# Four cross-attention layers on one core: another order for the first slots, and a last slot of its own

## The chip, the cores and the metric

The kernel runs on one core of one Trainium2 chip. The metric is the device time of one execution, in microseconds (us). Before the change it is 3528.97 us, the median of three runs (3528.64 to 3531.61).

Five engines run side by side, each with its own instruction stream: TensorE (PE in the profile) multiplies matrices and writes its results into PSUM, VectorE (DVE) and ScalarE (ACT) work on tiles of SBUF and PSUM, GpSimd (POOL) on tiles of SBUF, and SyncE (SP) issues DMAs. An engine executes its own instructions in the order in which they are written; engines wait for each other by semaphores.

## The reference

Four attention layers follow one another. x has 4 batches of 512 queries with 256 channels, the context 4 batches of 1024 keys with 512 channels. Layers 0, 2 and 3 are:

```python
q = x @ Wq; k = ctx @ Wk; v = ctx @ Wv          # 16 heads of 64
logits = q @ k.T / 8 + col_bias                 # col_bias: 4 key columns get -20 * (1 - mask)
x = softmax(logits) @ v @ Wo + bo + x
```

Layer 1 first scales x by its root mean square, and has 16 query heads of 16 on 4 key heads, without a bias. Everything is float32.

## The kernel before, in words

A float32 product is made from float16 halves: each operand is split into a high part (a float16 copy) and a low part (what is left of it), and three matmuls are summed. So the context, x, the weights, keys, queries and outputs are all split before they are used: ACT makes the high part (`ctx_h`, `w_h`, `k_h`, `q_h`, `o_h`), DVE or POOL the low part (`ctx_l` and so on). `x` is split by POOL.

The work is cut into 112 pairs p (two heads of one batch in layers 0, 2 and 3; a group of heads of one batch in layer 1). Slot s runs the scores and exponentials of pair s; beside them it projects keys and queries of pair s + 2 and values of pair s + 1, takes the row maxima of pair s + 1 (`maxima`: eight pieces u of two matmuls, each with two DVE instructions behind them), and ends pair s - 1: second half of P V, sums, reciprocals, output projection, and the addition to x. Slots -2 and -1 only prepare, slot 112 only ends pair 111. The order in each slot is written out by hand, once for each engine (`wide_slot`, `turned_slot`, `group_slot`). The two PSUM banks of `ps_j` are handed out in the order of `bank_users`; `take` waits until the bank's earlier user has been read.

What the change touches at the start: eight matmuls (`bias_matrix`, L1041) spread the bias of the marked columns into a tile, and ACT copies them out (`bias_out`, L1420); the maxima of piece u need copy u. They need `ext_k`, which DVE builds in five instructions (`token_rows`, steps 0 to 4, L1684 to L1692) from `iota` and the tokens. Before these DVE runs nine small instructions on the masks and tokens (L1794 to L1802, called the first constants below). The context comes in eight pieces n of 128 x 2048; four of them are staged in `pt` and `acc`, so that a later load waits for the low part of an earlier piece. DVE makes the low parts of pieces 0, 1, 4 and 5 (L1643), POOL those of 2, 3, 6 and 7 (L651).

What it touches at the end: in a slot, POOL adds the eight exponential tiles of a pair into `acc` (seven additions, `add`, L674). ACT and POOL split that sum (L1347, L678), PE sums it over partitions (L1008), ACT copies it out (L1356), DVE takes reciprocals of two halves of 256 columns (L1767), POOL multiplies (`normalize`, L695), ACT and POOL split the product (L1391, L700), PE projects it in two chunks c (`project_out`, L799), and DVE adds each to x (`add_out`, L1775). P V runs in two halves of four tiles (`attend`, L988): ACT copies the first out, DVE adds the second (L1758). On POOL `normalize(s - 1)` stands behind additions 1 to 3 of pair s, and on PE the output of pair s - 1 and the first half of P V of pair s stand ahead of score block 3.

## Time and profile before

| | |
|---|---|
| median of three runs | 3528.97 us |
| the profiled execution, whole / its span | 3528.61 us / 3526.7 us |
| PE busy | 3377.4 us, 96% of the span |
| DVE / ACT / POOL busy | 2338.4 / 1756.9 / 2197.3 us |
| granted PE clock, mean | 0.991 |

A timeline row gives start, duration, engine, line, operation and tile, and in brackets how long the engine had been idle and what released it. Times run from the first instruction of the span. A matmul's rows overlap the next ones: their starts are further apart or closer than their durations say. PE is busy nearly everywhere, except in the first 100 us and in the last 40.

### The profile page before, as it was taken

What the parts mean: (1) busy time and instruction counts of PE and PEld (TensorE: products, weight loads), DVE (VectorE), ACT (ScalarE), POOL (GpSimd) and SP (SyncE); (2) the same over time, 40 slices, a digit from 0 to 9 for tenths busy, and PEclk for the clock granted to TensorE, in tenths of its full rate; (3) what the DMA queues carried; (4) which work ended last, traced back from release to release, by engine and by line L of the source; (5) the groups of instructions that cost most, each with busy time, mean ns of one, the idle gap of its engine ahead of it and who ended that gap; (6) DMA issues with size and microseconds to landing.
All of it is one profiled execution on the core that took longest, in us unless ns stands there. A gap on an engine that the chain in (4) does not pass through costs nothing.

```text
span 3526.7 us, 70148 instructions
## 1 busy us (share of the span) xinstructions
PE 3377.4 (96%) x27432; PEld 1537.2 (44%) x27432; DVE 2338.4 (66%) x4440; ACT 1756.9 (50%) x2230; POOL 2197.3 (62%) x1057
## 2 busy tenths in 40 slices
PE   5999999999997888889999999999999999999997
PEld 2444444444442322234444444444444444444442
DVE  6666666666656788856666666666666666666663
ACT  4444444444445677764444444444544444444443
POOL 4877777767650000028776777777887777777766
PEclk8999999999999999999999999999999999999998
DMA  4000000000000000000000000000000000000000
GB/s 143 10 10 10 1 10 10 9 3 9 6 10 11 8 12 17 17 1 10 10 9 3 10 10 1 10 10 10 1 10 10 9 3 10 10 4 7 3 1 25
DMA packets 50161, 42.09 MB, mean 12 GB/s; under 512 B 4912, under 2 KB 42160, under 8 KB 49840
## 3 DMA queue, kind: packets, MB, share of 16 engines
q1 hardware_dynamic: 49840, 37.62, 3.6%
q8 instruction: 225, 3.69, 0.4%
q14 instruction: 96, 0.79, 0.1%
HBM read 32.36 MB, written 2.10 MB: 10 GB/s over the span
## 4 chain that ended last, share of the span: by engine, by line
PE 89%; ACT 3%; POOL 3%; DVE 3%; issue 2%; DMA 0%; POOLq 0%; ACTq 0%; DVEq 0%
PE ps_j L799 38%; PE ps_j L988 19%; PE ps_st L948 13%; PE ps_sm L882 6%; PE ps_st L933 3%; PE ps_j L975 3%; POOL acc L674 2%; ACT pt L1340 2%; PE ps_sm L962 2%; PE ps_j L1008 1%; PE ps_st L882 1%; PE ps_j L891 1%; PE ps_j L1024 0%; PE ps_j L999 0%; DVE nmg L1720 0%
## 5 line engine op out<-in xcount | busy, mean ns | idle before, releaser
L674 POOL TENSOR_TENSOR acc<-acc,pt 128x1024 f32<-128x1024 f32 x576 | 1380.0, 2396 | 559.6 <-ACT pt L1340 516.7
L1340 ACT ACTIVATE pt<-ps_st 128x1024 f32<-128x1024 f32 x768 | 742.6, 1019 | 544.0 <-PE ps_st L948 532.2
L988 PE MATMUL ps_j<-pt,v 128*64 128x512 f32 x3072 | 704.4, 600 | 2.1 <-DVE q_l L1635 1.3
L1730 DVE CUSTOM_DVE_ANT_0 ps_sm<-ps_sm,bias_m,nmx 128x512 f32<-128x512 f32 x666 | 480.4, 757 | 274.6 <-PE ps_j L882 229.5
L799 PE MATMUL ps_j<-w_h,ctx_h 128*128 128x128 f16 x3072 | 532.0, 220 | 0.5 <-DVE x L1775 0.5
L799 PE MATMUL ps_j<-w_l,ctx_h 128*128 128x128 f16 x3072 | 531.0, 219 | 0.0
L799 PE MATMUL ps_j<-w_h,ctx_l 128*128 128x128 f16 x3072 | 530.9, 219 | 0.0
L1730 DVE CUSTOM_DVE_ANT_0 ps_sm<-ps_sm,bias_m 128x512 f32<-128x512 f32 x486 | 334.6, 707 | 178.3 <-PE ps_j L882 165.4
L988 PEld LDWEIGHTS ps_j<-pt,v 128*64 128x64 f32 x3072 | 204.8, 137 | 415.6 <-issue 374.7
L695 POOL TENSOR_TENSOR o_un<-o_un,rinv 128x512 f32<-128x512 f32 x112 | 141.9, 1267 | 376.9 <-ACT rinv L1352 292.3
L1767 DVE RECIPROCAL rinv<-rinv 128x256 f32<-128x256 f32 x192 | 334.5, 1745 | 18.2 <-ACT rinv L1356 8.6
L1720 DVE TENSOR_REDUCE nmg<-ps_st 128x2 f32<-128x1024 f32 x248 | 296.0, 1218 | 45.3 <-PE ps_st L882 43.9
L799 PEld LDWEIGHTS ps_j<-w_h,ctx_h 128*128 128x128 f16 x3072 | 300.9, 98 | 53.5 <-issue 40.8
L799 PE MATMUL ps_j<-ctx_h,w_h 128*128 128x512 f16 x800 | 306.7, 383 | 16.8 <-DVE w_l L1635 12.5
L882 PE MATMUL ps_sm<-k_h,q_h 64*128 64x512 f16 x1160 | 295.2, 381 | 20.1 <-DVE nmx L1730 17.3
L1340 ACT ACTIVATE pt<-ps_sm 128x1024 f32<-128x1024 f32 x256 | 261.3, 1021 | 102.4 <-PE ps_sm L962 102.2
L799 PEld LDWEIGHTS ps_j<-w_l,ctx_h 128*128 128x128 f16 x3072 | 301.2, 98 | 10.7
L799 PE MATMUL ps_j<-ctx_l,w_h 128*128 128x512 f16 x800 | 305.7, 382 | 0.0
L799 PE MATMUL ps_j<-ctx_h,w_l 128*128 128x512 f16 x800 | 305.2, 382 | 0.0
L799 PEld LDWEIGHTS ps_j<-w_h,ctx_l 128*128 128x128 f16 x3072 | 301.2, 98 | 0.0
L948 PE MATMUL ps_st<-q_h,k_h 64*128 64x512 f16 x1488 | 282.4, 376 | 0.0
L948 PE MATMUL ps_st<-q_h,k_l 64*128 64x512 f16 x1488 | 282.3, 376 | 0.0
(164 smaller groups left out, 5292.1 us busy)
## 6 DMA issues: line engine op xcount, KB each, us to landing
w_raw<-wk SPq DMA_DIRECT2D x25, 256.0 KB, 2.7
pt<-ctx_t SPq DMA_DIRECT2D x6, 1024.0 KB, 7.8
w_raw<-wv SPq DMA_DIRECT2D x24, 256.0 KB, 3.7
wo_raw<-wo SPq DMA_DIRECT2D x28, 128.0 KB, 2.1
w_raw<-wq SPq DMA_DIRECT2D x24, 128.0 KB, 2.9
k_h<-k_l SPq DMA_DIRECT2D x72, 32.0 KB, 2.0
x<-x_t SPq DMA_DIRECT2D x4, 512.0 KB, 8.3
acc<-ctx_t SPq DMA_DIRECT2D x2, 1024.0 KB, 8.1
```

What stands on the lines that cost most here:

```text
L674: G.tensor_tensor(total, first, pt[:, n % RING, :], ALU.add).then_inc(s_acc, 1)
L695: G.tensor_tensor(o, o, rinv[:], ALU.mult).then_inc(s_o, 1)
L799: done = MM(dst, l, r, start=first and i == 0, stop=last and i == n - 1)
L882: last = MM(dst[h], queries_in(p, tile)[d, t * P:(t + 1) * P], k_h[d, r, half * HALF:(half + 1) * HALF], start=True, stop=True)
L933: MM(ps_st[:, j % 2, j // 2, :], ext_k[rows, buf, kt * P:(kt + 1) * P], ext_q[rows, p % 2, :], start=True, stop=False)
L948: last = MM(ps_st[:, side, h, :], k[d, r, keys], q[d, r, :], start=False, stop=n == 2)
L975: last = MM(bank("pv", p)[rows, :], values_of(p)[:, kt, g * GV:(g + 1) * GV], pt[:, (units(p) + 2 * kt + h // 2) % RING, h % 2 * TQ:(h % 2 ...
L988: last = MM(dst[h * HD:(h + 1) * HD, :], values_of(p)[:, kt, h * HD:(h + 1) * HD], pt[:, (units(p) + kt) % RING, h * TQ:(h + 1) * TQ], sta ...
L1340: A(pt[:, n % RING, :], src.rearrange("p h q -> p (h q)"), ACT.Exp).then_inc(s_exp, 1)
L1720: V.tensor_reduce(nmg[:, half, t, 2 * tile:2 * tile + 2], maxima_in(p, u), AX_X, ALU.max, negate=True).then_inc(s_max, 1)
L1730: last = V.tensor_tensor_reduce(out=src, in0=src, in1=bias_m[:, t, half * HALF:(half + 1) * HALF], scale=-1.0, scalar=nmx[:, 0, t, h:h + 1 ...
L1767: V.reciprocal(r, r).then_inc(s_rinv, 1)
```

## The change

**First slots.** Five of the nine constant loads (tokens, masks, flags, iota, norm_w) move from SP's queue to ACT's, ahead of ACT's first copy, and get a semaphore of their own (`s_early`); SP loads context piece 1 ahead of x. DVE runs the first constants at once, ahead of the low parts of context piece 0 and of the first weights. ACT's wait for the constants moves from behind its third instruction to its first bias copy. Of the eight bias matmuls and copies, two stay in slot -2, and six move between the maxima of slot -1 (on ACT, between its copies). The low parts of context pieces 4 and 5 move from DVE to POOL, which then makes 2 to 7. ACT's copy of piece 4 moves from slot -1 to the end of slot -2.

DVE's first instructions before (`order` of the streams; ctx_l is a low part of the context, w_l of the weights, tok_f to bias_q are the first constants, y_rms to ext_k the five steps):

```order
L1643 TENSOR_TENSOR ctx_l<-pt,ctx_h 128x4x512
L1635 SCALAR_TENSOR_TENSOR w_l<-w_raw,w_h 128x1280
L1794 TENSOR_SCALAR norm_w_sb<-norm_w_sb 128x2
...
L1802 TENSOR_TENSOR bias_q<-sq 128x512
L1643 TENSOR_TENSOR ctx_l<-pt,ctx_h 128x4x512
L1635 SCALAR_TENSOR_TENSOR k_l<-ps_j,k_h 128x512
L1684 TENSOR_SCALAR y_rms<-iota_sb,tok_f 128x1024
```

And now:

```order
L1915 TENSOR_SCALAR norm_w_sb<-norm_w_sb 128x2
...
L1923 TENSOR_TENSOR bias_q<-sq 128x512
L1766 TENSOR_TENSOR ctx_l<-pt,ctx_h 128x4x512
L1758 SCALAR_TENSOR_TENSOR w_l<-w_raw,w_h 128x1280
L1766 TENSOR_TENSOR ctx_l<-pt,ctx_h 128x4x512
L1758 SCALAR_TENSOR_TENSOR k_l<-ps_j,k_h 128x512
L1807 TENSOR_SCALAR y_rms<-iota_sb,tok_f 128x1024
```

The first constants now stand ahead of the low parts of context piece 0 and of the weights, for which PE's first matmul waits.

PE's order around the first maxima (`ps_sm<-k_h,q_h`), before:

```order
L1041 MATMUL ps_j<-ext_k,bias_q 128x512 x8
L882 MATMUL ps_sm<-k_h,q_h 128x512 x4
L799 MATMUL ps_j<-ctx_h,w_h 128x512
```

And now:

```order
L1080 MATMUL ps_j<-ext_k,bias_q 128x512 x2
L921 MATMUL ps_sm<-k_h,q_h 128x512 x2
L1080 MATMUL ps_j<-ext_k,bias_q 128x512
L921 MATMUL ps_sm<-k_h,q_h 128x512 x2
L1080 MATMUL ps_j<-ext_k,bias_q 128x512
L838 MATMUL ps_j<-ctx_h,w_h 128x512
```

Two bias matmuls stand ahead of the first maxima instead of eight; the others follow one by one.

**Last slot.** Slot 111 gets an order of its own (`last_slot` on each engine), and slot 112 is gone. PE runs all score blocks of pair 111 and its P V ahead of the output projection of pair 110; P V of all eight tiles is accumulated in one bank (`ps_sm[:, 0]`) instead of two halves. The seven additions move from POOL to DVE (`last_add`); the sum isn't split, but summed by PE as float32 (`last_sums`, into `ps_sm[:, 1]`). DVE takes reciprocals from PSUM and multiplies, in two halves of 256 columns; ACT and POOL (first half) or DVE (second half) split each half, PE projects it, DVE adds both chunks to x, and each chunk of the last batch leaves by a DMA of its own.

PE's order behind the sums of pair 110 (`L1008` before) in slot 111, before: a score block (L933, L948), output of pair 110, P V, score block, output, P V, sums:

```order
L1008 MATMUL ps_j<-sq,ones_h_sb 64x512 x4
L933 MATMUL ps_st<-ext_q,ext_k 128x512 x4
...
L799 MATMUL ps_j<-o_h,wo_h 128x512
...
L988 MATMUL ps_j<-pt,v 64x512 x8
L933 MATMUL ps_st<-ext_q,ext_k 128x512 x4
...
L988 MATMUL ps_j<-pt,v 64x512 x8
L1008 MATMUL ps_j<-sq,ones_h_sb 64x512 x4
L799 MATMUL ps_j<-o_h,wo_h 128x512
```

And now:

```order
L1047 MATMUL ps_j<-sq,ones_h_sb 64x512 x4
L1291 MATMUL ps_sm<-pt,v 64x512 x4
L972 MATMUL ps_st<-ext_q,ext_k 128x512 x4
...
L972 MATMUL ps_st<-ext_q,ext_k 128x512 x4
...
L1291 MATMUL ps_sm<-pt,v 64x512 x6
L1298 MATMUL ps_sm<-acc,ones_sb 64x512 x2
L1291 MATMUL ps_sm<-pt,v 64x512 x2
L838 MATMUL ps_j<-o_h,wo_h 128x512
```

The outputs of pair 110 now stand behind everything of pair 111 but its own output.

The diff, cut to its core:

```diff
 # bank_users
-    for s in range(-2, N + 1):
+    for s in range(-2, N):
+        if s == N - 1:
+            then("pvb", s - 1, 0)
+            then("sum", s - 1, 1)
+            then("out0", s - 1, 0)
+            then("out1", s - 1, 1)
+            continue
 # SP
             load_ctx(0)
             load_w(0)
+            load_ctx(1)
             load_x(0)
-            for dst, name in ((flags[:], "flags"), (iota[:], "iota"), (tok_i, "tokens"), (mask_t, "masks"),
-                              (norm_w[:], "norm_w"), (bo[:], "bo"), (ident[:], "ident"), (sel[:], "sel"),
-                              (unit[:], "unit")):
+            for dst, name in ((ident[:], "ident"), (bo[:], "bo"), (sel[:], "sel"), (unit[:], "unit")):
                 sp.dma_start(dst, a[name]).then_inc(s_const, 16)
-            load_ctx(1)
...
+            for c in range(CQ):
+                sp.wait_ge(s_x, 2 * (N - 1) + c + 1)
+                sp.dma_start(of_batch(x_out, B - 1)[:, c], of_batch(x32, B - 1)[:, c]).then_inc(s_done, 16)
 # POOL
-                    context_lo(6)
-                    context_lo(7)
+                    for n in range(4, 8):
+                        context_lo(n)
+            def last_slot():
+                q = N - 2
+                sums_lo(q)
+                normalize(q)
+                output_lo(q)
+                first = slice(0, TQ // 2)
+                pool.wait_ge(s_end_o_h, 1)
+                G.tensor_tensor(o_l[:, first], o_un[:, (N - 1) % 2, first], o_h[:, first], ALU.subtract
+                                ).then_inc(s_end_o_l0, 1)
 # PE
                 def score_block(i):
                     peak()
+                    if s == -1 and i < 3:
+                        bias_matrix(2 * i + 2)
...
+                    if s == -1 and i < 3:
+                        bias_matrix(2 * i + 3)
+            def last_attend(*tiles):
+                p = N - 1
+                for kt in tiles:
+                    pe.wait_ge(s_exp, units(p) + kt + 1)
+                    pe.wait_ge(s_v_sb, values_before(p) + 1 + kt // 4)
+                    for h in range(2):
+                        last = MM(end_pv[h * HD:(h + 1) * HD, :], values_of(p)[:, kt, h * HD:(h + 1) * HD],
+                                  pt[:, (units(p) + kt) % RING, h * TQ:(h + 1) * TQ], start=kt == 0, stop=kt == KT - 1)
+                    last.then_inc(s_end_pv, 1)
+            def last_slot():
+                p = N - 1
...
+                attend(p - 1, 1)
...
+                sums(p - 1)
+                last_attend(0, 1)
...
+                last_attend(4, 5, 6)
+                last_sums()
+                last_attend(7)
+                project_out(p - 1, 0)
+                project_out(p - 1, 1)
+                for half, ready in enumerate((s_end_o_l0, s_end_o_l1)):
+                    cols = slice(half * (TQ // 2), (half + 1) * (TQ // 2))
+                    pe.wait_ge(ready, 1)
+                    for c in range(CQ):
...
+                        done = products(end_out[:, c, cols], [(wo_h[:, cc], wo_l[:, cc], o_h[:, cols], o_l[:, cols])])
 # ACT
+            for dst, name in ((tok_i, "tokens"), (mask_t, "masks"), (flags[:], "flags"), (iota[:], "iota"),
+                              (norm_w[:], "norm_w")):
+                act.dma_start(dst, a[name]).then_inc(s_early, 16)
             context_hi(0)
...
-            act.wait_ge(s_const, 16 * (N_CONST - 1))
-            act.wait_ge(s_init, 1)
 # DVE
-            context_lo(0)
-            weights_lo(0)
-            dve.wait_ge(s_const, 16 * (N_CONST - 1))
+            dve.wait_ge(s_early, 16 * N_EARLY)
...
             V.tensor_tensor(bias_q[:], mask_t, sq[:, 1, :], ALU.subtract).then_inc(s_init, 1)
+            context_lo(0)
+            weights_lo(0)
...
-                if s == -1:
-                    context_lo(4)
-                if s == -1:
-                    context_lo(5)
+            def last_add(kt):
...
+                dve.wait_ge(s_exp, n + 1)
...
+                V.tensor_tensor(total, first, pt[:, n % RING, :], ALU.add).then_inc(s_end_add, 1)
+            def last_slot():
+                p = N - 1
+                last_add(1)
+                second_half(p - 1)
+                last_add(2)
+                last_add(3)
+                reciprocal(p - 1, 0)
+                reciprocal(p - 1, 1)
+                for kt in range(4, 8):
+                    last_add(kt)
...
+                dve.wait_ge(s_end_sum, 1)
+                dve.wait_ge(s_end_pv, KT)
+                for half in range(2):
+                    cols = slice(half * (TQ // 2), (half + 1) * (TQ // 2))
+                    V.reciprocal(rinv[:, cols], end_sum[:, cols]).then_inc(s_end_rinv, 1)
+                    dve.wait_ge(s_end_rinv, half + 1)
+                    V.tensor_tensor(o_un[:, p % 2, cols], end_pv[:, cols], rinv[:, cols], ALU.mult).then_inc(s_end_o, 1)
+                add_out(p - 1, 0)
+                dve.wait_ge(s_end_o_h, 2)
+                V.tensor_tensor(o_l[:, cols], o_un[:, p % 2, cols], o_h[:, cols], ALU.subtract).then_inc(s_end_o_l1, 1)
+                add_out(p - 1, 1)
```

## Rows read from the trace of the kernel before

**Rows 1.** Busy time of each engine in two stretches behind the start.
```profile
100.00:125.00 25.00, 22.79 (x171) 9.76 (x170) 15.21 (x29) 8.70 (x12) 23.59 (x12) 1.00 0.02 6
125.00:150.00 25.00, 25.00 (x224) 12.62 (x222) 17.18 (x37) 12.91 (x17) 18.92 (x11) 1.00 0.00 1
```
**Rows 2.** Timeline of ACT and PE in the first 80 us.
```profile
5.94 1.91 ACT L1264 ACTIVATE ctx_h<-pt 128x2048 f16<-128x2048 f32 x1 [3.94 <-DMA pt<-ctx_t]
...
12.47 0.61 PE L799 MATMUL ps_j<-ctx_h,w_h 128*128 128x512 f16 x1 [12.47 <-DVE w_l L1635]
12.87 0.63 PE L799 MATMUL ps_j<-ctx_l,w_h 128*128 128x512 f16 x1
...
35.12 0.61 PE L882 MATMUL ps_sm<-k_h,q_h 64*128 64x512 f16 x2
...
61.65 0.61 PE L882 MATMUL ps_sm<-k_h,q_h 64*128 64x512 f16 x2 [5.67 <-DVE nmx L1730]
...
63.94 0.61 PE L882 MATMUL ps_sm<-k_h,q_h 64*128 64x512 f16 x2 [1.68 <-DVE nmx L1730]
...
69.46 0.40 PE L933 MATMUL ps_st<-ext_q,ext_k 32*128 32x512 f16 x4
...
78.40 0.38 PE L799 MATMUL ps_j<-xh,w_h 128*128 128x512 f16 x1
```
**Rows 3.** Timeline of DVE: first constants, five steps, context piece 4.
```profile
12.34 0.49 DVE L1794 TENSOR_SCALAR norm_w_sb<-norm_w_sb 128x2 f32<-128x2 f32 x1
...
13.07 1.98 DVE L1796 TENSOR_SCALAR v_rms<-tok_f 128x12 f32<-128x12 f32 x1
...
17.80 2.28 DVE L1643 TENSOR_TENSOR ctx_l<-pt,ctx_h 128x2048 f16<-128x2048 f32 x1
...
20.60 4.18 DVE L1684 TENSOR_SCALAR y_rms<-iota_sb,tok_f 128x1024 f16<-128x1024 f16 x1
...
24.82 0.48 DVE L1686 TENSOR_SCALAR v_rms<-iota_sb,tok_f 128x1024 f16<-128x1024 f16 x1
...
27.98 1.28 DVE L1692 SCALAR_TENSOR_TENSOR ext_k<-y_rms,flags_sb,v_rms 128x1024 f16<-128x1024 f16 x1
...
55.09 5.02 DVE L1643 TENSOR_TENSOR ctx_l<-pt,ctx_h 128x2048 f16<-128x2048 f32 x1
```
**Rows 4.** Timeline of POOL: low parts of context pieces 2, 3, 6, 7.
```profile
20.44 4.06 POOL L651 TENSOR_TENSOR ctx_l<-pt,ctx_h 128x2048 f16<-128x2048 f32 x1 [5.43 <-ACT ctx_h L1264]
28.47 4.71 POOL L651 TENSOR_TENSOR ctx_l<-acc,ctx_h 128x2048 f16<-128x2048 f32 x1 [3.97 <-ACT ctx_h L1264]
...
53.90 4.06 POOL L651 TENSOR_TENSOR ctx_l<-pt,ctx_h 128x2048 f16<-128x2048 f32 x1 [15.76 <-ACT ctx_h L1264]
57.91 6.10 POOL L651 TENSOR_TENSOR ctx_l<-acc,ctx_h 128x2048 f16<-128x2048 f32 x1
```
**Rows 5.** Timeline of all engines in slots 111 and 112.
```profile
3480.55 3.65 PE L988 MATMUL ps_j<-pt,v 128*64 128x512 f32 x16
...
3487.79 3.37 DVE L1767 RECIPROCAL rinv<-rinv 128x256 f32<-128x256 f32 x2 [2.84 <-ACT rinv L1356]
3487.81 4.83 POOL L674 TENSOR_TENSOR acc<-acc,pt 128x1024 f32<-128x1024 f32 x2
...
3520.11 0.61 PE L799 MATMUL ps_j<-o_h,wo_h 128*128 128x512 f16 x1 [7.32 <-POOL o_l L700]
...
3522.89 0.69 DVE L1775 SCALAR_TENSOR_TENSOR x<-ps_j,x 128x512 f32<-128x512 f32 x1 [0.59 <-PE ps_j L799]
```
**Rows 6.** Groups of instructions by line and form, whole span: busy us, mean ns.
```profile
L1786 DVE TENSOR_TENSOR sq<-x,v_rms 128x512 f32<-128x512 f32 x4 | 2.6, 688 | 0.1
...
L1635 DVE SCALAR_TENSOR_TENSOR k_l<-ps_j,k_h 128x512 f16<-128x512 f32 x198 | 131.3, 663 | 171.7 <-ACT k_h L1303 167.2 <-ACT k_h L1300 4.4
...
L695 POOL TENSOR_TENSOR o_un<-o_un,rinv 128x512 f32<-128x512 f32 x112 | 141.9, 1267 | 376.9 <-ACT rinv L1352 292.3 <-DVE rinv L1767 84.7
L700 POOL TENSOR_TENSOR o_l<-o_un,o_h 128x512 f16<-128x512 f32 x112 | 129.5, 1157 | 142.8 <-ACT o_h L1391 142.8
...
L1303 ACT ACTIVATE k_h<-ps_j 128x512 f16<-128x512 f32 x192 | 114.6, 597 | 263.4 <-PE ps_j L799 262.1 <-DVE bias_q L1802 1.4
```

More of the change, by code:

```diff
@@ L167, in turned @@
 def turned(s):
-    return 0 <= s < N and not grouped(s) and not G0 - 3 <= s < G0
+    return 0 <= s < N - 1 and not grouped(s) and not G0 - 3 <= s < G0
 def place_of(p, u):
@@ L245, in bank_users @@
         if not grouped(s):
+            if s == -1:
+                then("bias", 2)
+                then("bias", 3)
             if rms_batch(s) is not None:
@@ L254, in bank_users @@
                     then("k0", s + 2)
+            if s == -1:
+                then("bias", 4)
+                then("bias", 5)
             if past:
@@ L262, in bank_users @@
                     then("q0", s + 2)
+            if s == -1:
+                then("bias", 6)
+                then("bias", 7)
             if past:
@@ L276, in bank_users @@
             if s == -2:
-                for i in range(8):
-                    then("bias", i)
+                then("bias", 0)
+                then("bias", 1)
             continue
@@ L534, in load_ctx, with load_w @@
                              [b, :, :, half * HALF:(half + 1) * HALF]).then_inc(s_ctx_in[n % STAGES], 16)
-            def load_w(w):
+            def load_w(w, first=0, last=3):
                 layer, q = layer_of_set(w), w - STARTS[layer_of_set(w)] // B
@@ L542, in load_w @@
                     parts = ((WK0, "wk", CK, P), (WQ0, "wq", CQ, P), (WV0, "wv", CK, P))
-                for col, name, chunks, n in parts:
+                for col, name, chunks, n in parts[first:last]:
                     sp.dma_start(
@@ L1240, in group_slot, with last_sums @@
                     group_attend(s, 7)
-            for s in range(-2, N + 1):
+            def last_attend(*tiles):
[7 more added lines that the diff above has]
+                    last.then_inc(s_end_pv, 1)
+            def last_sums():
+                pe.wait_ge(s_end_add, ADDS)
+                for h in range(2):
+                    last = MM(end_sum[h * HD:(h + 1) * HD, :], ones[:, 0:HD], acc[:, (N - 1) % 2, h * TQ:(h + 1) * TQ],
+                              start=True, stop=True)
+                last.then_inc(s_end_sum, 1)
+            def last_slot():
+                p = N - 1
+                extra_scores(p, 0)
+                turned_scores(p, 0)
+                attend(p - 1, 1)
+                extra_scores(p, 1)
+                turned_scores(p, 1)
+                sums(p - 1)
+                pe.wait_ge(s_max, units(N))
+                last_attend(0, 1)
+                extra_scores(p, 2)
+                turned_scores(p, 2)
+                last_attend(2, 3)
+                extra_scores(p, 3)
+                turned_scores(p, 3)
+                last_attend(4, 5, 6)
[7 more added lines that the diff above has]
+                    for c in range(CQ):
+                        cc = slice(c * P, (c + 1) * P)
+                        done = products(end_out[:, c, cols], [(wo_h[:, cc], wo_l[:, cc], o_h[:, cols], o_l[:, cols])])
+                        if half:
+                            done.then_inc(s_out, 1)
+            for s in range(-2, N - 1):
                 if grouped(s):
@@ L1432, in context, with bias @@
                         context_hi(n)
-                if s == -1:
-                    context(4)
+                def bias(*parts):
+                    for n in parts:
+                        bias_out(n)
                 if grouped(s - 1):
@@ L1448, in wide_slot @@
                     reciprocals_out(s - 1)
+                if s == -1:
+                    bias(2, 3)
                 if far:
@@ L1454, in wide_slot @@
                     context(5)
+                    bias(4, 5)
                 if now:
@@ L1471, in wide_slot @@
                 elif s == -1:
+                    bias(6, 7)
                     context(6, 7)
@@ L1493, in wide_slot @@
                 if s == -2:
-                    for i in range(8):
-                        bias_out(i)
+                    act.wait_ge(s_early, 16 * N_EARLY)
+                    act.wait_ge(s_init, 1)
+                    bias(0, 1)
+                    context(4)
                 if now and s % B == 0:
@@ L1613, in group_slot @@
                     values(s + 1, 1)
-            for s in range(-2, N + 1):
+            def last_slot():
+                p = N - 1
+                exponentials(p, 0)
+                exponentials(p, 1)
+                sums_hi(p - 1)
+                exponentials(p, 2)
+                exponentials(p, 3)
+                sums_out(p - 1)
+                for j in range(4, 8):
+                    exponentials(p, j)
+                output_hi(p - 1)
+                act.wait_ge(s_out, 2 * p)
+                act.wait_ge(s_o_l, p)
+                for half in range(2):
+                    cols = slice(half * (TQ // 2), (half + 1) * (TQ // 2))
+                    act.wait_ge(s_end_o, half + 1)
+                    A(o_h[:, cols], o_un[:, p % 2, cols], ACT.Copy).then_inc(s_end_o_h, 1)
+            for s in range(-2, N - 1):
                 if grouped(s):
@@ L1975, in _ @@
                     wide_slot(s)
+            last_slot()
 def constants(np):
```

61 lines of the change are left out of this document (47 added, 14 removed).

## The prediction

> **What bounds the kernel now.** I read the busy time by stages first, then the chain of waits at both ends, then the timeline of each engine there. From 125 us on PE is never idle, while POOL has 25.00 - 18.92 = 6.1 us of every 25 free [rows 1]. In the 100 slots between, nothing is edited, so the time can only come from the ends. At the start PE begins its first matmul at 12.47, its first maxima at 35.12, and slot 0 (the first bias-and-query matmul of the scores) at 69.46 [rows 2]; from there on all follows in a fixed order. So the head is worth what slot 0 starts earlier. At the end PE waits for POOL's low part of the output, 7.32 us in the last case [rows 5]: POOL does additions, split, product and split one behind the other.
>
> The reader is to see one more thing, as it decides the sum: what DVE and POOL do to each other. DVE's low part of a context piece takes 2.28 us at 17.80 and 5.02 at 55.09 [rows 3]. POOL had begun its own piece at 53.90 and ended it after a normal 4.06, at 57.96; its next, begun at 57.91, took 6.10 [rows 4]. So DVE waited until POOL's instruction was over, ran its 2.2 us, and POOL's next waited for that. Likewise a single step of the bias rows took 4.18 instead of 0.48 [rows 3], since POOL's piece ran from 20.44 to 24.50 [rows 4]. And POOL's piece at 28.47 took 4.71, 0.65 more than 4.06, beside DVE's step 4, which ended at 29.26. Whoever waits gets its turn when the other's instruction ends, even ahead of the other's next one.
>
> The Trainium skill (SBUF — State Buffer, Who interferes with whom) says that a VectorE instruction with two SBUF inputs and a GpSimd instruction that reads SBUF use one shared port, which the first to start holds to its end. The trace agrees with these 5.02 and 6.10 us. It speaks against this change, which puts DVE's two-input additions and steps beside POOL's work; if the two shared instead without waiting, the sum below would be 2.4 us lower at the end and 8.1 lower at the start.
>
> **The head, step by step.** (1) DVE now starts with the first constants. Their five loads are issued at once from ACT's queue; the first context piece, issued at the same moment, landed at 5.94 [rows 2], 5.2 us for 1 MB. The five carry half as much, so if they share with it, both are there by 5.94 + 2.6 = 8.5; I take 7.0. The skill (DMA: Bandwidth & Descriptors, Issuing engines are not separate DMA queues) says that loads of both queues run on the same 16 engines and interleave, so by it the piece would come up to 2.6 later; no row here shows it.
>
> (2) The nine instructions ran from 12.34 to 17.80, 5.46 us; 1.98 of it is one on 12 elements [rows 3]. POOL is now still waiting for x, so that I take 0.2 for that one and 3.7 for all: done at 10.7. (3) DVE's two low parts, between ACT's first copy (ended 7.85) and PE's first matmul (12.47) [rows 2], take 4.6: PE starts at 15.3, 2.8 later than before. (4) Twelve matmuls 0.4 apart [rows 2], 5.0: the first half of the keys is done at 20.3. (5) ACT copies it, 0.60 [rows 6], then copies context piece 2, 1.91 [rows 2]: POOL could begin on it at 22.8. (6) DVE meanwhile makes k_l, 0.66 [rows 6], and steps 0 and 1, 0.48 each: 22.6; step 2, 1.28 [rows 3], runs until 23.9. POOL has been waiting for a microsecond and takes the gap: 4.06, until 27.9. Step 3 follows, until 29.2. By then ACT has copied piece 3, so POOL takes that gap as well, until 33.3, and step 4 ends at 34.6, against 29.26 before. This is the weakest step: DVE leaves 0.04 us between its steps, and no row shows POOL waiting across such a gap.
>
> (7) Then k_l, q_l and two bias matmuls instead of eight: 1.7 us, so the first maxima start at 36.3, 1.2 later than before. (8) From there to slot 0 it was 69.46 - 35.12 = 34.3 [rows 2]. DVE's context pieces 4 and 5 are gone from it: PE's wait of 5.67 becomes one like its neighbour's of 1.68, 4.0 less. Six bias matmuls come in, four of them in such waits; for the two others, which stand ahead of projections, and for the banks that they use I add 1.0. ACT's bias copies are in time, as context copies ahead of them end before the maxima come round. So 31.3, and slot 0 starts at 67.6: **1.8 us gained**. POOL's two further pieces (2 x 4.06 and what DVE makes them wait) end about as slot 0 starts; behind them stands the split of x for pair 2, needed 9 us into the slot (before at 78.40 [rows 2]). It fits by 2 to 3 us. This is the cover of that edit; without it each microsecond late is one on PE.
>
> **The end, step by step.** Until DVE's reciprocals for pair 110 all is as before. (1) They began at 3487.79 and took 3.37 [rows 5]. Now additions 1 to 3 stand ahead; the third waits for the exponential of its tile, so the reciprocals come one addition later, and end at 3492.4. An addition is 1024 columns of float32 from SBUF: no row shows it on DVE. From below 2.28 / 2 = 1.1 (a piece of 2048 columns, rows 3), from above 2 x 0.69 = 1.4 (rows 6); I take 1.2, nearer to the piece. POOL needed 4.83 / 2 = 2.4 [rows 5]. (2) Additions 4 to 7: 4.8. POOL's product and low part of pair 110 fall into them, 1.27 and 1.16 [rows 6], and hold two of them up, 2.4 in all: 3499.6. (3) PE isn't later than that: behind the P V of pair 110, 3.65 for eight float32 matmuls from 3480.55 on [rows 5], it has 15 us for three score blocks and seven tiles of P V, 0.9 each. It waits for addition 7, then sums (two such matmuls, 0.9) and runs tile 7 (0.9): 3501.4. (4) DVE: two halves of reciprocal, 1.7, and product, 0.4 (half of 0.69 and a semaphore): 3505.6. Reciprocals from PSUM I cost like those from SBUF. (5) Behind that one addition to x for pair 110, 0.69, under which ACT copies the half, and the low part, 0.5: 3506.8. (6) Six half-wide matmuls: the six wide ones took from 3520.11 to 3522.89, 2.8 [rows 5]; half is 1.4: 3508.2. The first half lies beside DVE's second. (7) The last addition to x, 0.69: 3508.9. (8) Before, 3526.7 - 3523.58 = 3.1 us passed from there to the end of the span, for 512 KB; for 256 KB I take 2.7: 3511.6. **15.1 us gained.** Bounds: 17.8 if POOL holds up no addition and each takes 1.1; 12.5 if every addition takes 2.4, as POOL's do.
>
> **The sum.** The profiled execution took 3528.61 with a span of 3526.7, so 1.9 around it, which stay. 3528.61 - 1.8 - 15.1 = 3511.7. It is 0.4 below the median of the runs, so the forecast is **3512**.
>
> **Rivals.**
> Forecast, POOL takes both gaps between DVE's steps: 3512. For it speaks that DVE got in between POOL's pieces at 57.9. Chance 0.42.
> POOL takes one gap, as ACT's copy of piece 3 comes after step 3 has ended: step 4 is not held up, 4.1 less: 3508. PE's clock decides it: at half rate, as at 12.47, the queries that ACT copies first are done later. Chance 0.20.
> POOL takes none, as DVE's next step is there at once: 8.1 less, 3504. Against it stands only what I read from 57.9. Chance 0.20.
> The early loads or the first low parts come late: each microsecond past 7.0 moves steps (2) to (8) of the head alike. With 8.5 and both low parts held up by POOL's split of x (2 us) it is 3515. Nothing in the rows excludes it. Chance 0.10.
> The end gives less: DVE's additions cost as much as POOL's, 3515. Chance 0.05.
> Slower than before: POOL starts slot 0 late and never gets rid of that lag. Between 100 and 125 us POOL was busy for 23.59 and PE idle for 2.2 [rows 1]; if each slot lost that, 17 us would be used up in eight slots, and the 32 of the first layer would cost 70: 3580. Against it: from 125 us on POOL has 6.1 of 25 us free, more than the 3 us by which it can be further behind than before. Chance 0.02. The last 0.01 is for a change without effect.
>
> About 0.2% (7 us) is what a measurement of this kernel tells from no change. Every case but the last ones is below 3522: faster 0.96, within 0.2% 0.03, slower 0.01. The range goes from the third case with the better end (3504 less 2.7) to the late loads with the worse end: 3501 to 3518.
>
> **What would show it.** Right: PE's first matmul near 15.3, DVE's steps 3 and 4 each some 4 us behind the one before with POOL's pieces between, slot 0 near 67.6; at the end DVE's additions near 1.2 us, two of them longer by a POOL instruction, no wait of PE for POOL beyond 3 us, and the last addition to x some 15 us earlier. Five steps in one run of 5 us would show the third case. Wrong would be: slot 0 later than 69.5, PE idle in slots 0 to 3 for longer than the few microseconds before, or a last slot in which PE waits for exponentials.

## The result, and the profile after

The changed kernel takes 3515.19 us (median of six runs, 3513.87 to 3516.99) against 3530.29 us for the kernel before in the same comparison: a ratio of 0.9957 (95% interval 0.9947 to 0.9968), or 15.1 us less. The forecast of 3512, 17.0 us less than its base of 3528.97, lay 3 us below, and its range holds the time. The profiled execution took 3513.87 us with a span of 3512.0.

The start first. The rows are those of the timeline of DVE, POOL and PE after the change (start, duration, engine, line, what it does, and in brackets the idle time ahead of it and its releaser):

```profile
9.27 0.17 DVE L1915 TENSOR_SCALAR norm_w_sb<-norm_w_sb 128x2 f32<-128x2 f32 x1 [8.22 <-DMA norm_w_sb<-norm_w]
...
12.61 2.28 DVE L1766 TENSOR_TENSOR ctx_l<-pt,ctx_h 128x2048 f16<-128x2048 f32 x1
...
17.19 0.61 PE L838 MATMUL ps_j<-ctx_h,w_h 128*128 128x512 f16 x1 [17.19 <-DVE w_l L1758]
...
24.80 1.28 DVE L1811 SCALAR_TENSOR_TENSOR y_rms<-iota_sb,tok_f,y_rms 128x1024 f16<-128x1024 f16 x1
25.00 5.00 POOL L679 TENSOR_TENSOR ctx_l<-pt,ctx_h 128x2048 f16<-128x2048 f32 x1 [3.69 <-ACT ctx_h L1355]
26.12 4.96 DVE L1813 SCALAR_TENSOR_TENSOR v_rms<-iota_sb,tok_f,v_rms 128x1024 f16<-128x1024 f16 x1
29.97 5.03 POOL L679 TENSOR_TENSOR ctx_l<-acc,ctx_h 128x2048 f16<-128x2048 f32 x1
31.12 4.96 DVE L1815 SCALAR_TENSOR_TENSOR ext_k<-y_rms,flags_sb,v_rms 128x1024 f16<-128x1024 f16 x1
...
36.95 1.18 PE L1080 MATMUL ps_j<-ext_k,bias_q 32*128 32x512 f16 x2 [10.25 <-DVE k_l L1758]
38.06 0.61 PE L921 MATMUL ps_sm<-k_h,q_h 64*128 64x512 f16 x2
...
68.48 0.40 PE L972 MATMUL ps_st<-ext_q,ext_k 32*128 32x512 f16 x4
```

The reader is to see the interlocking in the middle: DVE's step 3 begins at 26.12 but ends only at 31.08, 1.1 us behind POOL's piece (25.00 to 30.00), and POOL's next, begun at 29.97, ends at 35.00, 1.1 us ahead of step 4. Each engine waits until the other's instruction is over, so that all four rows are 5 us long, where a step takes 1.28 by itself and a piece 4.06 [rows 3, 4]. PE stands idle for 10.25 us meanwhile. Slot 0 begins at 68.48, against 69.46 before [rows 2].

From there on the order of the work is the old one. POOL's lag dies out as it did [rows 1]; two stretches of 25 us (busy us of PE, PE's weight loads, DVE, ACT and POOL, then the granted clock, the DMA share and GB/s):

```profile
100.00:125.00 25.00, 22.78 (x185) 10.36 (x185) 15.20 (x31) 9.49 (x14) 23.59 (x12) 1.00 0.02 6
125.00:150.00 25.00, 25.00 (x209) 12.01 (x208) 16.94 (x35) 12.34 (x16) 18.94 (x10) 1.00 0.01 1
```

The last slot, in the timeline of all engines:

```profile
3477.45 0.40 PE L972 MATMUL ps_st<-ext_q,ext_k 32*128 32x512 f16 x4
...
3490.76 6.89 DVE L2099 TENSOR_TENSOR acc<-acc,pt 128x1024 f32<-128x1024 f32 x4
...
3497.70 1.93 PE L1298 MATMUL ps_sm<-acc,ones_sb 128*64 128x512 f32 x4 [2.82 <-DVE acc L2099]
3499.41 1.92 PE L1291 MATMUL ps_sm<-pt,v 128*64 128x512 f32 x4
...
3501.55 1.76 DVE L2117 RECIPROCAL rinv<-ps_sm 128x256 f32<-128x256 f32 x1 [3.90 <-PE ps_sm L1291]
...
3505.10 0.28 PE L838 MATMUL ps_st<-o_h,wo_h 128*128 128x256 f16 x1 [2.36 <-POOL o_l L737]
...
3507.41 1.29 DVE L2127 SCALAR_TENSOR_TENSOR x<-ps_st,x 128x512 f32<-128x512 f32 x2
```

From its first scores to the end of the span the last slot takes 3512.0 - 3477.45 = 34.55 us; the same stretch of before, slots 111 and 112, took 3526.7 - 3478.83 = 47.87. So 13.3 of the 14.7 us by which the span is shorter come from there. PE's wait for POOL, 7.32 us before [rows 5], is 2.36 now. What a reader overlooks easily is the pair at 3497.70: sums and tile 7 take 1.9 us each for four matmul rows, 0.48 a row, where P V took 3.65 us for sixteen, 0.23 a row [rows 5]. The windows of the trace show the clock (columns as above):

```profile
3495.00:3497.00 2.00, 0.00 (x0) 0.00 (x0) 1.90 (x2) 0.00 (x0) 0.24 (x1) 1.00 0.00 0
3498.00:3499.00 1.00, 1.00 (x4) 0.24 (x2) 0.00 (x0) 0.00 (x0) 0.00 (x0) 0.50 0.00 0
3499.00:3500.00 1.00, 1.00 (x4) 0.24 (x2) 0.00 (x0) 0.00 (x0) 0.00 (x0) 0.50 0.00 0
```

PE had idled for 2.82 us, and the granted clock (third number from the end) is 0.50, the 1.2 GHz level, while it runs the two.

### The profile page after: what moved, and what is told of

Its sections match the earlier page's. It is cut to its first block, busy times and chain, and to the rows that moved or that the text cites. A ratio compares the mean times of both kernels' runs of the same rounds, so it can differ in the third digit from the quotient of the medians.

```text
span 3512.0 us, 70156 instructions
## 1 busy us (share of the span) xinstructions
PE 3373.2 (96%) x27438; PEld 1537.1 (44%) x27438; DVE 2342.4 (67%) x4447; ACT 1755.5 (50%) x2228; POOL 2188.0 (62%) x1050
## 4 chain that ended last, share of the span: by engine, by line
PE 89%; ACT 3%; DVE 3%; POOL 2%; issue 2%; DMA 0%; ACTq 0%; DVEq 0%; POOLq 0%
PE ps_j L838 39%; PE ps_j L1027 19%; PE ps_st L987 13%; PE ps_sm L921 6%; PE ps_st L972 3%; PE ps_j L1014 3%; ACT pt L1434 2%; PE ps_sm L1001 2%; POOL acc L702 2%; PE ps_j L1047 1%; PE ps_st L921 1%; PE ps_j L930 1%; PE ps_j L1063 0%; PE ps_j L1038 0%; DVE nmg L1843 0%
## 5 line engine op out<-in xcount | busy, mean ns | idle before, releaser
L702 POOL TENSOR_TENSOR acc<-acc,pt 128x1024 f32<-128x1024 f32 x570 | 1365.3, 2395 | 553.0 <-ACT pt L1434 510.9
L1027 PE MATMUL ps_j<-pt,v 128*64 128x512 f32 x3040 | 696.4, 600 | 1.4 <-DVE q_l L1758 1.3
L987 PE MATMUL ps_st<-q_l,k_h 64*128 64x512 f16 x1488 | 282.3, 376 | 0.0
```

The source lines that it names most:

```text
L702: G.tensor_tensor(total, first, pt[:, n % RING, :], ALU.add).then_inc(s_acc, 1)
L987: last = MM(ps_st[:, side, h, :], k[d, r, keys], q[d, r, :], start=False, stop=n == 2)
L1027: last = MM(dst[h * HD:(h + 1) * HD, :], values_of(p)[:, kt, h * HD:(h + 1) * HD], pt[:, (units(p) + kt) % RING, h * TQ:(h + 1) * TQ], sta ...
```

## The experiments

My theory after this reading: the end gives nearly all; the start gives little, since late constants and POOL's pieces between DVE's steps use up what the shorter way behind them saves; and TensorE's clock moves both by 1 to 2 us. The rivals are named with each run. In the table "slot 0" is the start of slot 0, "middle" the way from there to the first scores of the last slot (pair 111), "end" from these to the end of the span, all from one profiled execution each.

| kernel | first bias matmul | slot 0 | middle | end | ratio to before (95%) |
|---|---|---|---|---|---|
| before | 30.14 | 69.46 | 3409.4 | 47.9 | 1 |
| after | 36.95 | 68.48 | 3409.0 | 34.6 | 0.9957 (0.9947 to 0.9968) |
| start alone | 36.58 | 70.85 | 3408.9 | 48.0 | 0.9996 (0.9987 to 1.0006) |
| end alone | 30.18 | 69.20 | 3412.3 | 34.3 | 0.9950 (0.9934 to 0.9967) |
| POOL held | 29.36 | 63.81 | 3406.5 | 32.8 | 0.9929 (0.9914 to 0.9944) |
| constants behind | 34.87 | 66.58 | 3409.1 | 34.5 | 0.9950 (0.9935 to 0.9965) |
| both | 26.36 | 59.86 | 3406.5 | 32.8 | 0.9922 (0.9907 to 0.9936) |
| PE kept busy at the end | 36.08 | 69.57 | 3408.8 | 31.9 | 0.9950 (0.9935 to 0.9965) |
| POOL behind the additions | 36.17 | 70.03 | 3408.8 | 31.0 | 0.9948 (0.9933 to 0.9963) |
| 30 matmuls to fill | 35.86 | 69.44 | 3408.8 | 34.5 | 0.9957 (0.9940 to 0.9973) |
| 46 matmuls to fill | 37.35 | 71.56 | 3409.0 | 34.5 | 0.9957 (0.9942 to 0.9972) |
| combined | 26.55 | 58.74 | 3409.2 | 30.2 | 0.9916 (0.9901 to 0.9930) |
| combined, waits filled | 27.54 | 57.10 | 3409.6 | 30.3 | 0.9905 (0.9889 to 0.9922) |

The middle differs by up to 5.8 us between executions although its code is the same everywhere, and the granted clock goes with it. Between two score blocks ahead of the last slot PE waits 2.7 to 2.8 us for POOL in every kernel (so it is not without a break between the two ends, as the prediction had it); behind this wait the clock was at half in eleven of the thirteen executions, and at full in "POOL held" and "both", whose middle is the shortest. After, then "POOL held", the same work (columns as above):

```profile
3459.15:3471.85 12.70, 9.74 (x41) 2.71 (x41) 5.06 (x11) 2.94 (x4) 9.42 (x5) 0.73 0.01 1
3454.80:3464.72 9.92, 6.96 (x43) 2.17 (x42) 5.07 (x11) 2.94 (x4) 8.73 (x5) 1.00 0.01 2
```

"End alone", with the longest middle, has two more short stretches near half clock (from 1362.3 and from 1474.9 us, 0.55 and 0.54), where after is at full. So edits of a few us are judged here by their own stretch of the trace, and the ratios only say whether the sum agrees. Each edit has one profile; four profiles of one and the same start lie 2.4 us apart, so a smaller difference in slot 0 tells nothing by itself.

### Each end alone

The new first slots with the old last slot, and the other way round; the diff is the one shown above, cut in two.

> The new first slots with the old last slot. If the gain is the sum of the two ends, as read from the two traces: slot 0 begins near 68.5 us, 1.0 earlier than before, the slots in between run 1.4 earlier, and the span is 1 to 2 us shorter than before (about 3525). If the head gains more than slot 0 shows (a lag that dies out later), the span is 5 us shorter or more; if it gains nothing of its own, the span is that of before within 0.5.

> The old first slots with the new last slot. If the two ends add up: 13.3 us less than before, a span near 3513.4, with slot 0 at 69.5. The rival, that the last slot needs the earlier start for its gain, would leave 10 us or less; if the forecast's 15.1 for the end were right and something else had cost 1.8, the span would be 3511.6.

The expected 1 to 2 us did not come: the start alone is worth nothing that can be measured (0.9996), and its slot 0 begins at 70.85, later than before. Four of these kernels share the start of after, instruction by instruction: after, the start alone, and the two that change only the end. Their slot 0 came at 68.48, 70.85, 69.57 and 70.03, 69.7 on average; the two with the old start had 69.46 and 69.20. So the 1.0 us that after's one profile shows is no gain: the start is the same to within what one execution differs from another. (Their first bias matmul came at 36.4 on average.) What differs shows in the clock column; start alone, then after, two windows each:

```profile
42.00:46.00 4.00, 4.00 (x13) 1.22 (x10) 0.00 (x0) 0.00 (x0) 2.57 (x1) 0.54 0.00 0
50.00:54.00 4.00, 4.00 (x45) 3.65 (x43) 0.00 (x0) 0.45 (x1) 2.63 (x1) 0.68 0.02 4
```

```profile
42.00:46.00 4.00, 3.79 (x14) 1.26 (x12) 0.80 (x3) 0.85 (x3) 2.94 (x1) 0.81 0.00 0
50.00:54.00 4.00, 4.00 (x33) 2.29 (x31) 0.00 (x0) 0.99 (x2) 1.74 (x1) 1.00 0.00 0
```

PE works through nearly all of both windows in both; in one it runs them at 0.54 and 0.68 of its clock, in the other at 0.81 and 1.00. From the first bias matmul to slot 0 the one takes 34.3 us, the other 31.5, at a mean granted clock of 0.72 and 0.79; in the two others of the four it is 0.72. The Trainium skill (TensorE: Matmul & The Clock Gate, Part 1: The HAM clock gate) says that the number of matmuls run at the low clock varies between runs of one kernel; these four starts agree.

The end alone gave its 13.5 us without the new start (34.3 against 47.9), as expected; the rival that it needs the earlier start falls.

### POOL held off DVE's steps

```diff
                     split_x_lo(0, 0)
+                    pool.wait_ge(s_ext_k, 1)
                     context_lo(2)
```

> POOL waits with context piece 2 until DVE's step 4 is done. If DVE's steps 3 and 4 take 4.96 us each because POOL's pieces stand between them: both take 1.0 to 1.4 here, step 4 ends at 28 to 29 instead of 36.1, the first maxima start some 7 us earlier (31), and so does slot 0 (61 to 62); span 3505. First rival, the two pieces that POOL then does 2 us later (they end at 33 and 37) are missed by PE or hold up DVE later: slot 0 gains 3 us or less. Second rival, the steps are slow by themselves (two inputs of float16 against a scalar): steps 3 and 4 stay near 5 us and nothing is gained.

```profile
25.89 1.28 DVE L1814 SCALAR_TENSOR_TENSOR v_rms<-iota_sb,tok_f,v_rms 128x1024 f16<-128x1024 f16 x1
27.21 1.28 DVE L1816 SCALAR_TENSOR_TENSOR ext_k<-y_rms,flags_sb,v_rms 128x1024 f16<-128x1024 f16 x1
28.53 0.69 DVE L1759 SCALAR_TENSOR_TENSOR k_l<-ps_j,k_h 128x512 f16<-128x512 f32 x1
28.57 4.06 POOL L679 TENSOR_TENSOR ctx_l<-pt,ctx_h 128x2048 f16<-128x2048 f32 x1 [7.04 <-ACT ctx_h L1356]
29.36 1.18 PE L1081 MATMUL ps_j<-ext_k,bias_q 32*128 32x512 f16 x2 [3.22 <-DVE k_l L1759]
```

Steps 3 and 4 take 1.28 us each instead of 4.96, POOL's piece 4.06 instead of 5.00, and the first bias matmul comes 7.6 us earlier than in after, 7.1 earlier than the average of the four. The rival of slow steps falls: the 3.7 us in each were POOL. That is the lock which the Trainium skill describes (SBUF — State Buffer, Who interferes with whom): who starts first holds the shared port for the whole instruction. One pair of rows in after does not fit it: w_l, whose two inputs lie in SBUF, took 2.32 us from 14.81 on instead of 1.49, and so was held up, but ended at 17.13, while POOL's split of x ran from 14.12 to 17.52.

Slot 0 came at 63.81, not at 61 to 62: from the bias matmul on it took 34.4 us, PE at half clock from 30 to 36 again. Against the four starts of after (69.7) it is 5.9 us. In the time it is more, 10 us by the two ratios: 2.5 us come in the middle, from the clock shown above, and 1.8 at the end, told next. Neither is a gain of this edit's own: "combined" holds POOL too and has a middle of 3409.2. The first rival, that POOL's later pieces are missed by PE, does not show: its lag is gone by 125 us here as well.

The same execution settled something that it was not made for. Its last slot has the same code as after's, and the same idle time ahead of the sums:

```profile
3490.56 1.08 PE L1299 MATMUL ps_sm<-acc,ones_sb 128*64 128x512 f32 x4 [2.82 <-DVE acc L2100]
3491.47 1.03 PE L1292 MATMUL ps_sm<-pt,v 128*64 128x512 f32 x4
```

Full clock, 0.95 us apart, and an end of 32.8 us instead of 34.6. Of the seven kernels with this last slot unchanged, five ran the sums at half clock (1.7 to 2.0 us) and two at full (1.08), all behind 2.82 us of idleness. So float32 operands aren't what makes the sums slow.

### The first constants behind the low parts

```diff
-            dve.wait_ge(s_early, 16 * N_EARLY)
+            context_lo(0)
+            weights_lo(0)
+            dve.wait_ge(s_early, 16 * N_EARLY)
             link(V.tensor_scalar(norm_w[:], ...
...
-            context_lo(0)
-            weights_lo(0)
             context_lo(1)
```

> DVE makes the first low parts of context and weights ahead of the first constants again, as before the change; all else as after. If the first matmul is late because DVE waits for loads that land at 9.3 and then spends 3.3 on constants: PE's first matmul at 13 to 14 instead of 17.2, everything behind it 3 to 3.5 us earlier, slot 0 near 65, while POOL still takes both gaps (steps 3 and 4 about 5 us each); span near 3508.7. The rival: the low parts then wait for ACT's copies and the weights' loads, and the constants run into POOL's split of x, so that first matmul or step 4 gain less than 1.5 us.

```profile
12.99 0.61 PE L838 MATMUL ps_j<-ctx_h,w_h 128*128 128x512 f16 x1 [12.99 <-DVE w_l L1758]
...
21.19 4.24 POOL L679 TENSOR_TENSOR ctx_l<-pt,ctx_h 128x2048 f16<-128x2048 f32 x1
21.55 4.17 DVE L1809 TENSOR_SCALAR v_rms<-iota_sb,tok_f 128x1024 f16<-128x1024 f16 x1
...
27.07 4.96 DVE L1813 SCALAR_TENSOR_TENSOR v_rms<-iota_sb,tok_f,v_rms 128x1024 f16<-128x1024 f16 x1
...
32.06 1.94 DVE L1815 SCALAR_TENSOR_TENSOR ext_k<-y_rms,flags_sb,v_rms 128x1024 f16<-128x1024 f16 x1
```

PE's first matmul comes 4.2 us earlier, as expected. But the lock takes part of it back: POOL now takes the gap ahead of step 1 and the one ahead of step 3, and beside its split of x step 4 takes 1.94 us. The first bias matmul is 2.1 us earlier than in after and 1.6 earlier than the average of the four, not 3 to 3.5, and slot 0 3.1 earlier than their average. It lies between the expectation and the rival, nearer to the rival.

### Both

> After with both edits of the first slots: POOL held until DVE's step 4 is done, and the first constants behind the low parts. If each is worth what it gave alone (the bias matmul 7.6 and 2.1 us earlier): with no POOL between the steps the 4.2 us by which PE's first matmul is earlier now reach step 4, which ends near 24.5; the first bias matmul comes near 26 and slot 0 at 58 to 61, depending on where TensorE's clock is at half; span near 3500. The rival: the context pieces' loads and POOL's split of x for pair 1 bind instead, and it is no earlier than with POOL held alone (slot 0 at 62 to 64).

```profile
24.20 1.28 DVE L1816 SCALAR_TENSOR_TENSOR ext_k<-y_rms,flags_sb,v_rms 128x1024 f16<-128x1024 f16 x1
...
26.36 0.37 PE L1081 MATMUL ps_j<-ext_k,bias_q 32*128 32x512 f16 x1 [3.43 <-DVE k_l L1759]
```

Of the 4.9 us by which PE's first matmul is now earlier than with POOL held alone (12.51 instead of 17.41), 3.0 arrive at the bias matmul: 26.36, 10.6 us earlier than in after. Slot 0 begins at 59.86, 9.9 earlier than the average of the four starts. The rival, no earlier than with POOL held alone, falls by the trace (59.86 against 63.81); the times do not tell the two apart (0.9922 and 0.9929, with overlapping intervals).

### The end: the idle PE and the sums

```diff
-                last_attend(4, 5, 6)
-                last_sums()
-                last_attend(7)
+                last_attend(4, 5, 6, 7)
                 project_out(p - 1, 0)
                 project_out(p - 1, 1)
+                last_sums()
```

> In the last slot tile 7 of P V and the output matmuls of pair 110 stand ahead of the sums, so that PE idles for 1 us instead of 2.8 before these. If sums and tile 7 took 1.93 and 1.92 us because the clock was at half after the idle stretch, and both stood in series: the sums now take 0.95, DVE's first reciprocal starts 1.1 us after addition 7 ends instead of 3.9, and the end comes 2.8 earlier. Rival, the sums are slow by their operands (float32 from the additions): 1.9 again, and 2.0 earlier for tile 7 alone. Second rival: the output matmuls of pair 110 wait for POOL's low part and hold the sums up, so that nothing is gained.

```profile
3498.59 1.08 PE L1298 MATMUL ps_sm<-acc,ones_sb 128*64 128x512 f32 x4 [0.57 <-DVE acc L2098]
3499.77 1.76 DVE L2116 RECIPROCAL rinv<-ps_sm 128x256 f32<-128x256 f32 x1 [1.24 <-PE ps_sm L1298]
```

PE idles 0.57 us ahead of the sums, they run at full clock, and the end takes 31.9 us: 2.7 less, 2.8 expected. The rival of slow operands falls here too, and so does the second, as the sums follow addition 7 at once. The clock fell later instead: the last twelve matmuls ran at half, and the last addition to x came 0.35 us later behind the last addition for pair 110, but the end of the span did not (see step (8) below). The four versions with a shorter wait ahead of the sums (0.2 to 1.1 us: this one, the next, and both combined ones) all ran them at full clock, against two of seven behind 2.82 us. That speaks for the shorter wait as the cause; with one execution of each it is not settled.

### The end: POOL behind the additions

```diff
                 sums_lo(q)
+                pool.wait_ge(s_end_add, ADDS)
                 normalize(q)
```

> In the last slot POOL's product and low part of pair 110 wait for addition 7. If the additions 5 and 6 take 2.1 us instead of 1.24 because POOL's instructions stand in their way: the four additions take 5.0 us instead of 6.89, and addition 7 ends 1.9 earlier; PE's end comes 1.9 earlier too, as the output of pair 110, now 3.5 us later than the additions, still lies beside DVE's reciprocals. Rival, the additions wait for something else (the exponentials' tiles, PE's reads of them): no change there, and the end is 1 to 2 us later for the late output of pair 110.

```profile
3492.17 5.15 DVE L2100 TENSOR_TENSOR acc<-acc,pt 128x1024 f32<-128x1024 f32 x4
...
3497.37 1.08 PE L1299 MATMUL ps_sm<-acc,ones_sb 128*64 128x512 f32 x4 [1.08 <-DVE acc L2100]
```

The four additions take 5.15 us instead of 6.89, so POOL's product and low part cost them 1.7, and the end is 3.5 us shorter: the 1.7, and the rest because PE's idle time shrinks to 1.08 us and both matmuls run at full clock. The rival falls; the later output of pair 110 does not show, as DVE adds it to x at the same place in its order.

### Filling PE's idle stretch at the start

```diff
+                    for _ in range(30):
+                        MM(ps_st[:, 0, 0, :], w_h[:, 0, WK0:WK0 + P], ctx_h[:, 0, 0, 0:HALF], start=True, stop=True)
                     pe.wait_ge(s_const, 16 * N_CONST)
```

> After with 30 more matmuls (results unused) in PE's idle stretch of 10.25 us ahead of the first bias matmul; nothing waits for them. They leave the same chain of DVE and POOL, so the bias matmul stays at 36.9. If the half clock between 29 and 43 comes from PE's idleness: it is at full there, PE's matmuls from 36.95 on take half (a bias matmul 0.37 instead of 0.6, the keys' twelve 2.6 instead of 4.2), slot 0 comes 2 to 3 us earlier, near 66. Rival, the clock there is at half whatever PE does: the 30 take 13 us, the bias matmul comes 3 us later, and slot 0 near 71.

> As the first filled version, with 46 matmuls instead of 30 in the idle stretch of 10.25 us, so that PE idles 0.6 us ahead of the first bias matmul and not 4.1. If that remaining gap of 4.1 let the clock fall: full clock from 36 to 44 now, the keys' twelve in 2.6 us, from the first bias matmul to slot 0 30 to 31.5 us instead of 33.6. Rival: it falls all the same and the way to slot 0 stays at 33 to 34 us.

With 30 matmuls (25.10 to 31.74, at full clock) PE still idled 4.12 us ahead of the bias matmul, and the clock was at half from 36 to 44 as without them: my expectation missed. So did its rival, as the 30 ran at full clock and took 6.6 us, not 13. With 46 it idled 0.68, and the granted clock held out longer, but not long:

```profile
36.00:40.00 4.00, 2.06 (x9) 0.47 (x6) 3.08 (x7) 2.16 (x3) 3.92 (x2) 0.96 0.86 271
40.00:42.00 2.00, 1.76 (x5) 0.52 (x6) 1.21 (x5) 1.82 (x3) 2.00 (x2) 0.50 0.00 0
42.00:44.00 2.00, 2.00 (x6) 0.69 (x5) 0.29 (x2) 0.02 (x1) 2.00 (x1) 0.50 0.00 0
```

Behind the first pieces of maxima, with short pieces of work and a wait of 1.28 us for DVE between them, it fell all the same, and slot 0 came at 71.56. Filling the one long stretch gains nothing; whether filling the short waits behind it helps is tried next.

### Combined

Both edits of the start, POOL behind the additions, and tile 7 ahead of the sums; then the same with 14 unused matmuls ahead of the first bias matmul and 4 behind each of five pieces of maxima.

```diff
-                last_attend(4, 5, 6)
+                last_attend(4, 5, 6, 7)
                 last_sums()
-                last_attend(7)
...
                 def score_block(i):
                     peak()
+                    if s == -1:
+                        fill(4)
...
+                    fill(14)
                     pe.wait_ge(s_const, 16 * N_CONST)
```

> Both edits of the first slots (POOL held until step 4, first constants behind the low parts), and in the last slot POOL's product and low part behind addition 7, and tile 7 of P V ahead of the sums. If the parts add up: slot 0 between 59 and 62 as with both head edits alone, depending on the stretches at half clock; the last slot, from its first scores to the end of the span, 30 us (34.6 in after, 31.9 and 31.0 with one edit each); span 3496 to 3498, time about 3499, 3 below both head edits alone. The rival: the output of pair 110, which ACT's copy of the last output's first half waits for, now comes 1.2 us too late and takes the gain of tile 7 back (last slot 31 or more).

> The combined version with matmuls whose results are unused in PE's waits of the first slots: 14 ahead of the first bias matmul (a wait of 3.4 us with both head edits), 4 behind each of five pieces of maxima (waits of 1.1 to 1.7 us). If the half clock there comes from PE's own idle time, the clock is at full from 26 to 58, the keys' twelve matmuls take 2.6 instead of 4.2 us, and slot 0 comes 2 to 3 us earlier, near 57. Rival: the clock falls nevertheless, and at half rate the added matmuls (1.7 us for four instead of 0.9) are longer than the waits that they fill: slot 0 the same or up to 3 us later.

The end takes 30.2 us, as expected; the rival of 31 or more falls. Two windows in PE's waits, first without the added matmuls, then with them:

```profile
28.00:30.00 2.00, 0.94 (x5) 0.23 (x3) 1.41 (x4) 2.00 (x2) 2.00 (x2) 0.50 1.03 253
50.00:52.00 2.00, 0.61 (x2) 0.14 (x2) 1.20 (x5) 2.00 (x2) 1.61 (x1) 0.50 0.00 0
```

```profile
28.00:30.00 2.00, 1.75 (x8) 0.50 (x7) 1.20 (x3) 1.95 (x3) 2.00 (x2) 1.00 0.96 237
50.00:52.00 2.00, 0.39 (x2) 0.12 (x2) 1.49 (x4) 1.18 (x1) 2.00 (x1) 1.00 0.00 0
```

With them the clock stays at full from 23 to 52 us (over the whole span its mean is 0.995 to 0.996 in the four executions, against 0.993 to 0.994 without), and from the first bias matmul to slot 0 it takes 29.6 us instead of 32.2. Slot 0 comes at 57.10, near the 57 expected, but only 1.6 earlier than without them, as the clock had been at half from 19 to 22.4, so that the 14 matmuls ended late and the first bias matmul came 1.0 later. At 3500.09 and 3497.80 us both versions are faster than after and before; which of the two is the faster is not settled by the times, whose intervals overlap.

## Why the prediction was right, and where not

The sum was near because the end is nearly all of it, and because its two errors, 1.8 us too much at either end, were small. The end, step by step, each from the first scores of the last slot (3478.83 before, 3477.45 after):

| step of the prediction | forecast | measured |
|---|---|---|
| (1) reciprocals of pair 110 end | 13.6 | 13.4 |
| (2) additions 4 to 7, two held up by POOL | 7.2 | 6.8 |
| (3) sums and tile 7, to DVE's first reciprocal | 1.8 | 3.9 |
| (4) two halves of reciprocal and product | 4.2 | 4.3 |
| (5) to (7) low part, matmuls, additions to x | 3.3 | 2.8 |
| (8) the last DMA, to the end of the span | 2.7 | 3.3 |
| together | 32.8 | 34.55 |

- The additions: 1.23 to 1.25 us alone on DVE, 1.2 forecast; the two that POOL held up took 2.1. Held off POOL, the four took 1.7 us less; step (2) had put POOL's part at 2.4.
- Step (3) is the term that was mis-sized: 3.9 us against 1.8. 0.9 for each of the two is right at full clock; the two executions that had it took 2.2 for the step, so 1.7 of the 2.1 missing are the clock. That their whole end took 32.8, as forecast, is luck: the other misses cancel there. I had taken the matmuls' duration from a busy stretch and put them behind a wait of PE without asking what the clock does there, though PE's first rows [rows 2] stand at half clock too.
- Step (8) took 3.3 us instead of 2.7. I had put it down for 256 KB alone and left out pair 110: its batch of 512 KB, whose last addition to x now comes just ahead of those of pair 111, is issued at 3507.45, and the two chunks of 256 KB behind it from 3508.13 on. So 1.05 MB leave at the end where 0.52 MB left before. Before, then after (DMA share and GB/s stand last):

```profile
3524.40:3525.80 1.40, 0.00 (x0) 0.00 (x0) 0.00 (x0) 0.00 (x0) 0.00 (x0) 1.00 0.95 358
3508.40:3511.10 2.70, 0.00 (x0) 0.00 (x0) 0.30 (x1) 0.00 (x0) 0.00 (x0) 1.00 1.00 379
```

  The span ends 0.9 us behind either window. In all eleven executions with the new last slot it ends 4.5 to 4.6 us behind pair 110's last addition to x, also in the four in which pair 111's last addition came 0.35 us later. So it is the output of pair 110, and not pair 111's last addition, that sets the very end; no run sent it earlier, so what that would give is not shown.

The start was forecast to gain 1.8 us, and gained nothing.

- (1) The early loads landed at 9.27, not at 7.0, past even my bound of 8.5: the last of five, 1 KB, took 6.4 us from issue to landing. So the rival of late loads came true in part, and so did its other half, the first low parts (w_l took 2.32 us beside POOL's split of x, and 1.49 without it). The context piece landed no later for it (copied from 6.05 on, against 5.94 [rows 2]); by the rule of the Trainium skill that I weighed there (DMA: Bandwidth & Descriptors, Issuing engines are not separate DMA queues), that loads of both queues interleave on the same engines, my estimate was up to 2.6 later, and that did not come.
- (2) 3.3 us instead of 3.7 and (3) 4.6 as forecast: PE's first matmul at 17.19 instead of 15.3. (4) 5.1 instead of 5.0.
- (5), (6): the step that I had called the weakest held. POOL took both gaps, each step came 5.0 us behind the last, and step 4 ended at 36.08 (34.6 forecast), 1.5 late, of the 1.9 by which PE's first matmul was. Both rivals in which POOL takes one gap or none fall.
- (8) From the first maxima to slot 0: 34.3 before, 31.3 forecast; 30.4 in after (mean granted clock 0.80), and 33.2, 32.4 and 32.8 in the three other executions of the same start (0.72 to 0.73). PE's wait of 5.67 us [rows 2] has become one of 1.67, as forecast. But at a clock like that of before (0.71) only 1.2 to 2.0 us are gained, not 3.0: this term was too large, and what uses up the rest is not shown.
- Together: slot 0 came at 69.7 on average instead of 67.6. Of these 2.1 us 1.3 had arisen by the first maxima, and 0.9 behind them.

So the lock was the largest item of the start, as forecast, and yet the gain was not there: two steps longer by 3.7 us each, 7.4 in all, where the forecast had two of 4.06. The other rivals: the additions on DVE cost half of POOL's; POOL's lag died out by 125 us, so the slower case did not come.

## What to carry to other kernels

Look for DVE instructions with two SBUF inputs (or steps of a chain that others wait for) beside POOL's long ones: here POOL got in between two of them in a gap of 0.04 us, and one wait on POOL's side gave 5.9 us at the start, another 1.7 at the end. When a matmul is put behind a wait of PE, price it at both clock levels, and choose its place in the order so that PE has work until the wait ends. When work is put off to the end, count its transfers there too: a late output of 512 KB went out ahead of the last one. And judge a few us at one end by several executions of that end, not by one profile: here one showed a gain of 1.0 us that the four together did not.

## What the runs showed of the hardware

- Behind the same 2.82 us of idleness PE ran the same sums at half clock in five executions and at full clock in two.
- In ACT's queue the small loads issued behind large ones landed late: the tokens, 6 KB and first, took 2.3 us from issue to landing; flags, 3 KB behind 256 KB, 5.6; norm_w, 1 KB behind another 256 KB, 6.4. SP's queue was loading context and weights meanwhile, and no run reordered the loads, so that the cause isn't shown.
- A low-part piece of POOL that had been waiting took its turn in the 0.04 us that DVE leaves between two steps: both pieces in after, both in "constants behind".
- At the end 1.05 MB kept the DMA engines busy at a share of 1.00 and 379 GB/s for 2.7 us.
- One instruction on 12 elements that took 1.98 us beside POOL [rows 3] took 0.17 while POOL waited, and a cast of 512 columns 0.43 alone and 1.2 beside POOL's split of x.
